# Dense stage of a two-FFN transformer block: the down products as three fp32r terms, accumulated by inner tile, with the low parts made on GpSimd

**Trace summary.** The page is one execution under the profiler, slowest core; times in us unless marked ns, Lnnn a source line. Parts: engine busy times, 40 slices in busy tenths (PEclk is TensorE's granted clock), DMA queues, the critical chain, the costliest instruction groups (busy, mean ns, idle before and its releaser), DMA issues. The chain is left out here.

```text
span 3626.7 us, 58627 instructions
## 1 busy us (share of the span) xinstructions
PE 3405.1 (94%) x21064; PEld 2878.7 (79%) x21064; DVE 1757.8 (48%) x5881; ACT 1241.4 (34%) x2160; POOL 1420.0 (39%) x1459
## 2 busy tenths in 40 slices
PE   7999999999999779899899999979999999999998
PEld 6888879999999646666666666648888889999998
DVE  5555533232332257777777677745555432333332
ACT  3333311111111135555555565543333311111111
POOL 0000024555554456666666566510000045555553
PEclk9999999999999779999999999989999999999999
DMA  3222258888887256556655655632222377788884
GB/s 123 71 73 77 78 195 289 268 263 265 266 264 267 38 127 148 146 140 149 153 139 142 150 145 143 149 110 79 78 78 78 92 268 265 262 266 266 264 269 136
DMA packets 270752, 614.57 MB, mean 169 GB/s; under 512 B 55792, under 2 KB 178736, under 8 KB 253360
## 3 DMA queue, kind: packets, MB, share of 16 engines
q1 hardware_dynamic: 233136, 553.71, 48.3%
q0 software_dynamic: 37376, 57.71, 8.3%
HBM read 404.02 MB, written 71.99 MB: 131 GB/s over the span
## 5 line engine op out<-in xcount | busy, mean ns | idle before, releaser
L594 PE MATMUL d_up<-d_e_xT,d_held_w 128*128 128x160 f32 x6144 | 866.4, 299 | 1.5 <-ACT d_e_xT L750 1.3
L594 PEld LDWEIGHTS d_up<-d_e_xT,d_held_w 128*128 128x128 f32 x6144 | 842.6, 190 | 3.6 <-issue 2.4
L455 POOL TENSOR_TENSOR d_e_unused<-d_e_unused 128x1 f32<-128x1 f32 x192 | 51.2, 267 | 1532.1 <-DVE d_cum_idx L904 983.4
L1796 DVE CUSTOM_DVE_ANT_0 at_ring<-at_ring,at_mask 128x512 f32<-128x512 f32 (+3 forms) x1024 | 491.0, 510 | 265.2 <-PE at_ring L1477 263.5
L955 DVE TENSOR_TENSOR d_e_hT<-d_up,d_e_silu 128x480 f32<-128x480 f32 x256 | 168.2, 657 | 864.7 <-ACT d_e_silu L759 864.6
L604 PE MATMUL d_down<-d_e_hT,d_held_w 128*128 128x160 f32 x3072 | 440.6, 300 | 6.0 <-DVE d_e_hT L955 2.0
L604 PEld LDWEIGHTS d_down<-d_e_hT,d_held_w 128*128 128x128 f32 x3072 | 423.3, 190 | 12.8 <-issue 12.8
L1630 ACT ACTIVATE at_prob<-at_score 128x512 f32<-128x512 f32 (+1 forms) x704 | 373.2, 561 | 127.1 <-PE at_score L1524 122.9
L759 ACT ACTIVATE d_e_silu<-d_up 128x480 f32<-128x480 f32 x256 | 146.3, 571 | 761.4 <-PE d_up L594 761.4
L1477 PE MATMUL at_ring<-at_stacks 96*128 96x512 f32 (+3 forms) x1024 | 322.9, 370 | 87.2 <-DMA at_stacks<-at_parts 61.3
L1477 PEld LDWEIGHTS at_ring<-at_stacks 96*128 96x128 f32 x1024 | 191.2, 205 | 246.4 <-DMA at_stacks<-at_parts 71.9
(11 more groups left out here) (204 smaller groups left out, 5163.9 us busy)
## 6 DMA issues: line engine op xcount, KB each, us to landing
d_held_w<-in_experts SPq DMA_DIRECT2D x128, 2304.0 KB, 10.1
at_stacks<-at_parts SPq DMA_DIRECT2D x768, 128.0 KB, 2.4
xtab<-d_xln SPq DMA_DIRECT2D x32, 512.0 KB, 3.4
at_rot_ks<-at_lat_k SPq DMA_DIRECT2D x128, 128.0 KB, 2.1
at_rot_qs<-at_lat_q SPq DMA_DIRECT2D x128, 128.0 KB, 2.1
d_xin<-in_x SPq DMA_DIRECT2D x16, 512.0 KB, 5.4
d_xres<-in_x SPq DMA_DIRECT2D x16, 512.0 KB, 4.6
x<-d_xout SPq DMA_DIRECT2D x16, 512.0 KB, 3.1
```

The source lines that it names most:

```text
L594: last = pe.matmul(dst[:, j * CAP:(j + 1) * CAP], e_w1[k][:, c, o:o + P], e_xT[:, c, k, :], start=(c == 0), stop=(c == CC - 1))
L1796: last = dve.tensor_tensor_reduce(w[:, j * width:(j + 1) * width], w[:, j * width:(j + 1) * width], mask[:, BLK - width:BLK], -1.0, 3.0e38 ...
```

**Timings so far.**

| What | Value |
|---|---|
| profiled execution, its own time | 3628.38 us |
| span of that execution | 3626.7 us |
| TensorE matmul busy | 3405.1 us (94%) |
| VectorE busy | 1757.8 us (48%) |
| ScalarE busy | 1241.4 us (34%) |
| GpSimd busy | 1420.0 us (39%) |
| stretch 130 to 230 us (dense stage) | TensorE 99.81, VectorE 54.23, ScalarE 38.55, GpSimd 0.00 us; granted clock 1.00 |

**Computes.**

```python
shared = swiglu(x, shared_w1, shared_w2)        # w1: 1536 x 256, w2: 256 x 768
gates = softmax(x @ wg.T)                       # 64 experts
w, idx = top_k(gates, 8); w = w / w.sum()
combined = sum over the 8 experts of w * swiglu(x, expert_w1[e], expert_w2[e])
ffn = shared + combined

x = x + 0.5 * ffn(layernorm(x))
x = x + attention(layernorm(x))
x = x + 0.5 * ffn(layernorm(x))
```

**Patch.** The inner product `x1 * silu(x2)` is written over the silu tile; ScalarE rounds it to fp32r (`h_hi`), and GpSimd subtracts that from it (`h_lo`). `w2` is split in the same way once per FFN, by ScalarE and GpSimd. The down products become three fp32r terms, and their loop runs over the inner tiles on the outside and all four row tiles on the inside, in both PSUM banks. There is one `hT` instead of two, and one `xT`. In the set-up GpSimd also makes five sixths of the low part of `w1`, and a copy that VectorE made. `route_c` is cut in two (`route_c`, `route_d`), and pieces of the routing move between other products; in the first block the ranks and the next block's transposes move. In the last block GpSimd's gathers stand between its subtractions, and loads of expert weights are issued later.

```diff
-        hT_0 = early(1, "hT0", [P, FC, BLK])
-        xT_0 = early(1, "xT0", [P, CC, BLK])
-        xT_hi_0 = early(1, "xT_hi0", [P, CC, BLK], FR)
-        w1_hi = early(2, "w1_hi", [P, CC, 2 * F], FR)
-        w1_lo = early(2, "w1_lo", [P, CC, 2 * F], FR)
-        hT_1 = early(3, "hT1", [P, FC, BLK])
-        w2 = early(3, "w2", [P, FC, C])
+        xT = early(0, "xT", [P, CC, BLK])
+        xT_hi_0 = early(0, "xT_hi0", [P, CC, BLK], FR)
+        w1_hi = early(1, "w1_hi", [P, CC, 2 * F], FR)
+        w1_lo = early(1, "w1_lo", [P, CC, 2 * F], FR)
+        h_hi = early(2, "h_hi", [P, FC, BLK], FR)
+        w2_lo = early(2, "w2_lo", [P, FC, C], FR)
+
+        arriving = ExitStack()
+        arriving.enter_context(nc.sbuf_tensor(f"{tag}_before_w2", [P, FC * (BLK - C)], F32))
+        w2 = arriving.enter_context(nc.sbuf_tensor(f"{tag}_w2", [P, FC, C], F32))
+        arriving.close()
+        h_lo = early(3, "h_lo", [P, FC, BLK], FR)
+        w2_hi = early(3, "w2_hi", [P, FC, C], FR)
         for area in reversed(areas):
             area.close()
-        held_w = [sb(f"held_w{k}", [P, n]) for k, n in enumerate((5 * TPB * C, FC * BLK + 2 * CC * BLK, 2 * CC * 2 * F,
-                                                                  FC * BLK + FC * C))]
+        held_w = [sb(f"held_w{k}", [P, n]) for k, n in enumerate((4 * TPB * C + TPB * BLK // 2, 2 * CC * 2 * F,
+                                                                  FC * BLK + FC * C, FC * BLK + FC * C))]
...
                 sp.wait_ge(down_ready, 2 * (NBLK - 1))
                 sp.wait_ge(tables_kept[0], 48 * (NBLK // 2))
                 load_expert(0)
+                sp.wait_ge(up_ready, NBLK * FC)
                 load_expert(1)
-                sp.wait_ge(up_ready, NBLK * FC)
-                load_expert(2)
                 keep_out(Blk(NBLK // 2 - 1, 1))
                 sp.wait_ge(down_ready, 2 * NBLK)
+                load_expert(2)
                 load_expert(3)
...
+                pool.wait_ge(w1_hi_ready, 2)
+                for k in range(1, FC):
+                    pool.tensor_tensor(w1_piece(w1_lo[:], [k]), w1_piece(w1, [k]), w1_piece(w1_hi[:], [k]).bitcast(F32),
+                                       ALU.subtract).then_inc(pool_set, 1)
+                pool.wait_ge(const_in, 16 * N_CONST)
+                pool.tensor_copy(tri[:], tri_f[:]).then_inc(pool_set, 1)
+                pool.wait_ge(w1_hi_ready, 3)
+                pool.tensor_tensor(w2_lo[:], w2[:], w2_hi[:].bitcast(F32), ALU.subtract).then_inc(pool_set, 1)
...
-                pool.wait_ge(pad_kept, 16 * 4)
-                for b in range(2):
-                    pool.wait_ge(tables_kept[b], 48 * (NBLK // 2))
-                gather_cum(0)
-                gather_x(0)
+                def lo(b, f):
+                    pool.wait_ge(h_hi_ready, b.i * FC + f + 1)
+                    pool.tensor_tensor(h_lo[:, f, :], silu[f % 2][:], h_hi[:, f, :].bitcast(F32), ALU.subtract)\
+                        .then_inc(h_ready, 1)
+
+                def dense_turn(b, more):
+                    lo(b, 0)
+                    if not more:
+                        pool.wait_ge(pad_kept, 16 * 4)
+                        for k in range(2):
+                            pool.wait_ge(tables_kept[k], 48 * (NBLK // 2))
+                        gather_cum(0)
+                    lo(b, 1)
+                    lo(b, 2)
+                    lo(b, 3)
+                    if not more:
+                        gather_x(0)
+                    lo(b, 4)
+                    lo(b, 5)
+
+                pairs_loop(nc, pool, NBLK, dense_turn)
                 gather_cum(1)
...
                 def up(b, f):
 
-                    need(pe, h_ready, b.i * FC + f - 1)
+                    need(pe, prod_ready, b.i * FC + f - 1)
                     if f == 0:
                         pe.wait_ge(xT_split, b.i + 1)
-                    if first(b) and f < 2:
-                        pe.wait_ge(w1_split, f + 1)
+                    if first(b):
+                        if f == 0:
+                            pe.wait_ge(w1_split, 1)
+                        else:
+                            pe.wait_ge(pool_set, f)
...
-                def downs(b, q):
-                    need(pe, out_ready, 2 * b.i + q - 1)
-                    for t in range(2 * q, 2 * q + 2):
-                        for f in range(FC):
-                            pe_ready = b.i * FC + f + 1
-                            if t == 0:
-                                pe.wait_ge(h_ready, pe_ready)
-                            last = pe.matmul(down[q][:, (t % 2) * C:(t % 2 + 1) * C],
-                                             hT[b.odd][:, f, t * P:(t + 1) * P], w2[:, f, :],
-                                             start=(f == 0), stop=(f == FC - 1))
-                    last.then_inc(down_ready, 1)
+                def downs(b, parts):
+                    if 0 in parts:
+                        need(pe, out_ready, 2 * b.i)
+                    for f in parts:
+                        pe.wait_ge(h_ready, b.i * FC + f + 1)
+                        for t in range(TPB):
+                            for h, w in ((h_hi, w2_hi), (h_hi, w2_lo), (h_lo, w2_hi)):
+                                last = pe.matmul(down[t // 2][:, (t % 2) * C:(t % 2 + 1) * C],
+                                                 h[:, f, t * P:(t + 1) * P], w[:, f, :],
+                                                 start=(f == 0 and t % 2 == 0 and h is h_hi and w is w2_hi),
+                                                 stop=(f == FC - 1 and h is h_lo), skip_group_check=True)
+                            if f == FC - 1 and t % 2 == 1:
+                                last.then_inc(down_ready, 1)
 
                 def turn_rows(g):
                     pe.wait_ge(x_rows_in, 16 * CH * (g + 1))
@@ -621,17 +660,16 @@
                     up(b, 0)
                     pe.wait_ge(const_in, 16 * N_CONST)
                     logits(b)
-                    up(b, 1)
-                    up(b, 2)
-                    up(b, 3)
-                    pe.wait_ge(w1_split, 3)
+                    for f in range(1, FC):
+                        up(b, f)
+                    pe.wait_ge(pool_set, FC)
                     ranks(b)
-                    up(b, 4)
+                    pe.wait_ge(pool_set, FC + 1)
+                    downs(b, [0, 1])
                     turn_x(b.plus(1))
-                    up(b, 5)
+                    downs(b, [2])
                     logits(b.plus(1))
-                    downs(b, 0)
-                    downs(b, 1)
+                    downs(b, [3, 4, 5])
                     ranks(b.plus(1))
 
                 def turn(b, more):
@@ -647,13 +685,15 @@
                         up(b, f)
                     if more:
                         ranks(b.plus(1))
-                    downs(b, 0)
-                    if not more:
+                    if more:
+                        downs(b, range(FC))
+                    else:
+                        downs(b, [0, 1, 2])
                         pe.wait_ge(cum_read, NBLK)
                         turn_rows(0)
-                    downs(b, 1)
-                    if not more:
+                        downs(b, [3, 4])
                         turn_rows_tail(0)
+                        downs(b, [5])
 
...
+                    act.wait_ge(prod_ready, b.i * FC + f + 1)
+                    act.activation(h_hi[:, f, :], silu[f % 2][:], ACT.Copy).then_inc(h_hi_ready, 1)
...
+                act.wait_ge(const_in, 16 * N_CONST)
+                act.activation(w2_hi[:], w2[:], ACT.Copy).then_inc(w1_hi_ready, 1)
...
-                    st.settle()
-
+
+                def route_d(b):
+                    st.settle()
                     need(dve, cum_ready, b.i)
...
                 def product(b, f):
                     dve.wait_ge(silu_ready, b.i * FC + f + 1)
-
-                    need(dve, down_ready, 2 * (b.i - 1))
-                    dve.tensor_tensor(hT[b.odd][:, f, :], up1[f % 2][:], silu[f % 2][:], ALU.mult)\
-                       .then_inc(h_ready, 1)
+                    dve.tensor_tensor(silu[f % 2][:], up1[f % 2][:], silu[f % 2][:], ALU.mult).then_inc(prod_ready, 1)
...
                         route_b(b)
-                        dve.wait_ge(const_in, 16 * N_CONST)
-                        dve.tensor_copy(tri[:], tri_f[:]).then_inc(w1_split, 1)
                         route_c(b)
                         product(b, 3)
-                        cum_out(b)
+                        route_d(b)
                         product(b, 4)
                         product(b, 5)
+                        cum_out(b)
                         route_a(b.plus(1))
                         lo_xT(b.plus(1))
                         ln_stats(b.plus(2))
                         route_b(b.plus(1))
+                        route_c(b.plus(1))
+                        route_d(b.plus(1))
                         ln_apply(b.plus(2))
```

(126 more changed lines are left out.)

**Effect.** The edit hardly moved the run time (+0.24%).

The changed kernel takes 3638.43 us (median of 20 runs) against 3629.73 us for the kernel before (median of 20 runs): a ratio of 1.0024, interval 1.0016 to 1.0032. It is slower by 8.7 us. The profiled execution took 3641.99 us, with a span of 3640.3 us.

What follows compares the result with a forecast made beforehand. The prediction took TensorE to set the dense stage's pace, a block's time being the sum of its matmuls. Per block 1.9 + 0.4 - 1.1 = 1.2 us, over 32 blocks 38 us, gave 3593 us, range 3564 to 3614 us.

Steps and rivals of the forecast that it cites:

- The reordered start and the last block, with later expert weights: Start and last block of the dense stage: the new order and later weight loads cost nothing, within some microseconds.
- The down products: Dense stage, per block: 72 fp32r records replace 48 fp32 records of 10.63 us and take 8.7 us, 1.9 us less.
- The added wait: Dense stage, per block: ScalarE's wait and copy delay exponential and third product 1.3 us; fifth up tile waits about 1.1 us.
- The removed wait ahead of the sixth up tile: Dense stage, per block: smaller routing pieces on VectorE may remove a wait of 0.2 to 0.6 us, say 0.4 us.
- The net gain of a block: Dense stage: 1.9 + 0.4 - 1.1 = 1.2 us per block of 512 rows, 38 us over 32 blocks.
- The named other side: Dense stage: GpSimd slows VectorE's routing or ScalarE's waits recur; 3 us lost per block, near 3653 us; slower 0.05.

**Why the prediction was wrong.**

A time near 3593 us was forecast, with 38 us gained in the dense stages; measured were 3638.43 us, 8.7 us more than before. Of the 45 us between forecast and measurement, by the stages of the two profiled executions, 22.8 us are time that the expert stages took longer, and 22.3 us are gain that the dense stages didn't bring (15.7 us instead of 38 us).

- **Main cause of the measured outcome, and the step that failed: "The reordered start and the last block, with later expert weights, I put at nothing."** What made the kernel slower is a late load: the experts' row counts, for which VectorE and behind it TensorE wait at each start of the experts. The new high and low parts of the products and of `w2` lie in the buffers of the third and the fourth expert, so the weights of both wait for the last down product, and two weight loads instead of one are then issued ahead of the row counts. VectorE waits 14.06 us for the counts in the first expert group (4.99 us before), and TensorE 9.12 us for the products behind them (0.28 us before). Then TensorE runs 24 matmuls in 6.34 instead of 3.50 us, at a granted clock of 0.54, about the lower of its two levels. The expert stage becomes 11.6 us longer in the first FFN and 11.2 us in the second, together more than the 15.7 us that the dense stages gain. Issuing the counts ahead of these weights brought the changed kernel to 3621.03 us; issuing the third expert's weights late, ahead of the counts, in the kernel before, with nothing else of the change, raised it to 3651.46 us. The first of these two changes gives back 17.4 us. So the late counts are what makes the kernel slower than before, but not the whole miss: 3621.03 us is still 28 us above the forecast.
- **The down products: right.** 8.7 us per block were forecast from the same matmul form in attention, and 8.74 us were measured. The kernel before took 10.46 us from its first down product to the next transposes, so 1.72 us are gained, where 1.9 us had been put down from the busy time of 10.63 us, which holds the tail of the last matmul.
- **The added wait: right in size.** ScalarE, which now stands still for the product and then copies, was to put the third product back so that the fifth up tile waits 1.1 us. The trace has 14 such waits in the first FFN's blocks from 62 to 474 us, 13.1 us in all or 0.94 us each. With the exponential computed ahead of that copy they fell to 7.3 us.
- **The removed wait ahead of the sixth up tile: misread.** 0.4 us per block were put down for it, from idle times of 0.2 to 0.6 us. But the 0.62 us stand in the row of the weight loads; the row of the matmul at the same time shows 0.19 us:

```profile
230.37 0.50 PE L550 MATMUL d_up<-d_xT_hi,d_w_hi 128*128 128x512 f32 x1 [0.19 <-DVE d_hT L878]
```

  The kernel before has six such waits from 60 to 480 us, one in every second block and 1.1 us in all, so about 0.1 us per block was there to be gained. After the change it is gone.
- **The net gain of a block: 1.2 us forecast, 0.88 us measured** in the first FFN: 30.82 us from one block's transposes to the next (ten blocks) became 29.94 us (seven blocks). The three terms as measured give it: 1.72 + 0.1 - 0.94 us.
- **The start is not at nothing either.** The third block's transposes begin at 59.42 us before and 61.85 us after, the fourth's at 90.36 and 93.69 us. A wait of 6.03 us ahead of the first block's ranks is gone, but the second block's transposes come later, its routing follows them, and TensorE waits 4.05 us ahead of the ranks of that block and 2.06 us ahead of the transposes (0.30 and 1.19 us before). The next block runs partly at the lower clock, 0.83 of full speed in the stretch from 62 to 72 us. No run has the old start with the rest of the change, so this part is read from the traces alone.
- **The last block gained little.** TensorE waits there 7.59 us for the gathered rows (1.94 us before), so what its shorter down products save is spent in that wait. From the sixteenth block's transposes to the first expert's up product the first FFN takes 68.56 us, and took 68.78 us before. So its 7.25 us are 10.4 us gained in the twelve steady turns between, 0.2 us at the end, and 3.3 us lost at the start.
- **The named other side was the wrong one.** GpSimd slowing VectorE's routing, or ScalarE's waits at every up tile, was to be the way to a slower kernel. The first effect exists: one multiplication of the routing went from 0.42 to 1.48 us. But in the steady blocks it lies behind the third product, where no matmul waits for it. Of the up tiles there the fifth alone waits, and the dense stages as wholes became shorter.

In the Trainium skill, the page "DMA: Bandwidth & Descriptors", section "Queues, rings and completion order", says that each DMA engine takes the descriptors of a ring in order. By that rule a load queued behind another 2304 KB starts later by about the time of these bytes, an estimated 5.6 us at the 419 GB/s that the changed kernel's transfers reached from 531 to 541 us. The trace agrees, with 21.2 us from issue to landing behind two weight loads against 14.1 us behind one.

**What to carry to other kernels.**

When a change alters which buffer may be loaded when, follow every load that shares the queue, and ask who waits for the last one in it: here a small consumer of a late load, placed ahead of other work on an in-order engine, cost more than the new arithmetic gained. A time read from the same instruction form elsewhere in the trace held well (8.7 us forecast, 8.74 us measured); the first and last turns need a sum of their own. Read an idle time from the row of the engine that sets the pace: 0.62 us stood in the row of the weight loads, 0.19 us in that of the matmuls. After a long wait, count what follows it at the lower clock as part of the wait: here 2.84 us behind 9.12 us.

**What the runs showed of the hardware.**

One multiplication of the routing, 128x256 in float32 with both inputs in SBUF, took 0.42 us in the kernel before, where GpSimd is idle, and 1.48 us in the kernel after, where it meets a subtraction of GpSimd. The groups of its tile, before:

```profile
L860 DVE TENSOR_TENSOR d_gscaled<-d_gate,d_thalf x13: 424/425/427, 74.7 to 444.5; 128x256 f32<-128x256 f32 x13
```

and after:

```profile
L907 DVE TENSOR_TENSOR d_gscaled<-d_gate,d_thalf x14: 1462/1478/1487, 81.2 to 470.7; 128x256 f32<-128x256 f32 x14
```

The difference of 1.05 us is most of one subtraction (1.29 us). In one block the subtraction starts at 230.87 us and the multiplication at 230.96 us, and it ends 0.28 us after the subtraction. Whether it stands still meanwhile or runs slowly isn't shown. The inner product, with one input in PSUM and one in SBUF, took 0.69 us in both kernels, also where it lies under a subtraction. In the Trainium skill, the page "SBUF — State Buffer", section "Who interferes with whom", says that a VectorE instruction with two SBUF inputs contends with a GpSimd instruction that reads SBUF, as the second input comes through a shared interface. The trace agrees with it, with 1.48 against 0.42 us. The delay also goes the other way: where VectorE's subtraction for `xT_lo`, with both inputs in SBUF, is under way first (233.42 to 234.63 us), GpSimd's takes 1.54 instead of 1.29 us.

TensorE, which had the full clock up to a wait of 9.12 us, ran at 0.54 of it, about the lower of its two levels, in the 6.4 us behind, and at 1.00 again after that. The exact moment of the fall isn't known from these figures.
